# Moving the weight transfers, GpSimd's weight splits and one V bias in a gated attention and mixture-of-experts block

### Which function is being tuned?

```python
x = x + jnp.tanh(g_xattn[0]) * _L0_xattn_ref(_layernorm(x), ctx_1024, ctx_1024, ...)  # 16 heads of 8 columns
x = x + jnp.tanh(g_ffn[0]) * _L0_ffn_ref(_layernorm(x), Wg, W1, b1, W2, b2, W3, b3)   # 16 experts
x = x + jnp.tanh(g_xattn[1]) * _L1_xattn_ref(_layernorm(x), ctx_1024, ...)            # one head of 128
x = x + jnp.tanh(g_ffn[1]) * jnp.tanh(_layernorm(x) @ W @ A1 @ A2 + bias)

# the experts: sigmoid scores; the 2 best of 4 groups, then the 4 best experts in them
for e in range(16):
    we = jnp.sum(weights * (indices == e), axis=-1)
    h = jax.nn.silu(x2 @ W1[e].T + b1[e]) * (x2 @ W3[e].T + b3[e])
    y = y + (h @ W2[e].T + b2[e]) * we[:, None]
```

### Which lines change?

The first weight transfer is issued ahead of the first Q rows of half 1 and the second after the maxima of sequence 0; the other four follow the maxima of sequences 1 to 4 (before: transfers 0 to 5 followed those of 1 to 6). GpSimd does all 16 splits before the root of half 0's norm 2 (before: 10 splits, the root, then 6). It no longer waits for the normalised rows there. The bias of the first V's second half comes after split 4 (before: after split 1). The bias of the second V is added in the expert loop, in two operations behind the weightings 17 and 19 (before: right after the last split).

```diff
             for n in range(3):
                 for part in range(3):
                     place_rows(n, part)
+            load_weights(0)
             place_rows(3, 0)
             place_maxima(0)
+            load_weights(1)
             for part in (1, 2):
                 place_rows(3, part)
             place_maxima(1)
-            load_weights(0)
+            load_weights(2)
             sp.dma_start(b2_sb[:, :], b2).then_inc(b2_in, 16)
             sp.dma_start(bcol[:, :, :], b_cols).then_inc(bcol_in, 16)
             for b in range(2, B):
                 place_maxima(b)
-                if b <= len(CHUNKS):
-                    load_weights(b - 1)
+                if b + 1 < len(CHUNKS):
+                    load_weights(b + 1)
...
             add_bias(0, 0)
             for e in range(E):
                 split_w(e)
-                if e == 1:
+                if e == 4:
                     add_bias(0, 1)
-                if e == SPLITS_FIRST - 1:
-                    root(2, 0)
-                    pool.wait_ge(xn_ready, norm_count(2, 0))
-            for h in range(HALVES):
-                add_bias(1, h)
+            root(2, 0)
...
                 if u == 1:
                     root(2, 1)
                     pool.wait_ge(xn_ready, norm_count(2, 1))
+                if u in (E + 1, E + 3):
+                    add_bias(1, (u - E) // 2)
```

More of the change, by code:

```diff
@@ L68 @@
 CHUNKS = ((0, 2), (2, 5), (5, 8), (8, 11), (11, 14), (14, 16))
-SPLITS_FIRST = 10
 STARTED = 2
```

### Where does the old version spend its time?

The page is one execution under the profiler, slowest core; times in us unless marked ns, Lnnn a source line. Parts: engine busy times, 40 slices in busy tenths (PEclk is TensorE's granted clock), DMA queues, the critical chain, the costliest instruction groups (busy, mean ns, idle before and its releaser), DMA issues.

```text
span 184.8 us, 3229 instructions
## 1 busy us (share of the span) xinstructions
PE 164.3 (89%) x1050; PEld 104.6 (57%) x1050; DVE 128.5 (70%) x336; ACT 94.2 (51%) x186; POOL 86.3 (47%) x89
## 2 busy tenths in 40 slices
PE   7657998898898959999999999999999999678973
PEld 2212545444465525535788767778888878355632
DVE  6674489888885892226668798866697767499951
ACT  3235257777776514232456855556646475625230
POOL 8245020499937970223455364646658554132110
PEclk9996999999999555555799999999999999969985
DMA  4967714554430000322133233173434410000011
GB/s 136 297 172 202 200 36 108 150 187 136 129 90 1 4 0 23 98 59 57 60 87 123 78 119 108 34 202 127 126 112 128 133 60 4 0 0 0 0 57 57
DMA packets 12175, 17.08 MB, mean 92 GB/s; under 512 B 1744, under 2 KB 7008, under 8 KB 12160
## 3 DMA queue, kind: packets, MB, share of 16 engines
q1 hardware_dynamic: 12160, 16.89, 31.3%
HBM read 13.09 MB, written 0.59 MB: 74 GB/s over the span
## 4 chain that ended last, share of the span: by engine, by line
PE 57%; DVE 22%; ACT 6%; issue 5%; POOL 3%; DMA 3%; SPq 1%; POOLq 0%; DVEq 0%; ACTq 0%
PE ps L703 8%; PE ps L705 7%; PE ps L704 7%; PE ps L730 4%; DMA x<-x 3%; PE ps L773 3%; POOL stage L433 3%; PE ps L823 3%; PE ps L826 3%; PE ps L824 3%; DVE ps L1047 2%; PE ps L682 2%; PE ps L651 2%; DVE xn L956 2%; DVE negm L1111 2%
## 5 line engine op out<-in xcount | busy, mean ns | idle before, releaser
L433 POOL TENSOR_TENSOR stage<-stage,web_sb 128x512 f32<-128x512 f32 x32 | 41.3, 1292 | 45.1 <-ACT stage L513 32.3
L1039 DVE TENSOR_TENSOR hl<-ps,hh 128x512 fp32r<-128x512 f32 x32 | 22.1, 691 | 19.5 <-ACT hh L502 19.2
L513 ACT ACTIVATE stage<-ps,bcol 128x512 f32<-128x512 f32 x32 | 22.0, 688 | 19.0 <-PE ps L705 17.4
L703 PE MATMUL ps<-xh,wh 128*128 128x512 f32 x64 | 29.4, 459 | 0.5 <-DVE hl L1039 0.4
L502 ACT ACTIVATE hh<-ps 128x512 fp32r<-128x512 f32 x32 | 19.1, 597 | 17.2 <-DVE ps L1047 16.9
L705 PE MATMUL ps<-xh,wl 128*128 128x512 f32 x64 | 27.1, 424 | 0.0
L704 PE MATMUL ps<-xl,wh 128*128 128x512 f32 x64 | 27.0, 422 | 0.0
L1111 DVE TENSOR_REDUCE negm<-ps 128x4 f32<-128x512 f32 x32 | 21.5, 683 | 7.8 <-PE ps L730 7.2
L1047 DVE SCALAR_TENSOR_TENSOR ps<-ps,bcol,stage 128x512 f32<-128x512 f32 x32 | 24.1, 754 | 2.7 <-POOL stage L433 2.6
L535 ACT ACTIVATE pe<-ps 128x512 f32<-128x512 f32 x32 | 19.0, 596 | 7.2 <-PE ps L757 5.7
L378 POOL TENSOR_TENSOR rstd<-var_eps,minus_half 128x4 f32<-128x4 f32 (+1 forms) x10 | 8.9, 891 | 23.1 <-DVE var_eps L951 23.1
(11 more groups left out here) (135 smaller groups left out, 264.9 us busy)
## 6 DMA issues: line engine op xcount, KB each, us to landing
web_sb<-web_dram SPq DMA_DIRECT2D x30, 256.0 KB, 3.3
w_raw<-w_big SPq DMA_DIRECT2D x4, 576.0 KB, 3.9
ks<-parts SPq DMA_DIRECT2D x12, 128.0 KB, 2.4
qs<-parts SPq DMA_DIRECT2D x12, 128.0 KB, 2.4
w_raw<-w_big SPq DMA_DIRECT2D x2, 384.0 KB, 4.4
wb<-w_b SPq DMA_DIRECT2D x1, 528.0 KB, 6.7
x<-x SPq DMA_DIRECT2D x2, 256.0 KB, 4.4
ctx_sb<-ctx_t SPq DMA_DIRECT2D x2, 256.0 KB, 5.3
```

Source lines behind the costliest of these rows:

```text
L433: pool.tensor_tensor(sw[:, u % SRING, :], sw[:, u % SRING, :], web[:, u % WEB, :], ALU.mult).then_inc(sw_done, 1)
L513: act.activation(sw[:, u % SRING, :], ps[:, a_bank(u), :], ACT.Silu, bias=bcol[:, u % E, 0:1]).then_inc(s_done, 1)
L703: pe_.matmul(ps[:, bank, :], wh[:, e, cols], xh[:, half(h)], start=True, stop=False)
L1039: dve.tensor_tensor(hl[:, u % HRING, :], ps[:, c_bank(u), :], hh[:, u % HRING, :].bitcast(F32), ALU.subtract).then_inc(lo_done, 1)
```

### What were the times without the change?

| | before |
|---|---|
| median of 3 runs | 185.11 us (184.99 to 186.15) |
| the profiled execution's own time | 186.62 us |
| its span in the profile | 184.8 us |
| TensorE busy | 164.3 us (89%) |
| VectorE busy | 128.5 us (70%) |
| ScalarE busy | 94.2 us (51%) |
| GpSimd busy | 86.3 us (47%) |
| mean granted clock of TensorE | 0.883 of full speed |
| chain that ended last | PE 57%, DVE 22%, ACT 6%, issue 5%, POOL 3%, DMA 3% |

### Faster or slower?

The edit saved 3.1% of the run time.

The changed kernel takes 180.19 us, the median of four runs (178.39 to 181.59). The kernel before, in four runs beside it, takes 185.05 us (184.84 to 186.15). The ratio is 0.969, with a 95% interval of 0.961 to 0.978: 2.2 to 3.9% faster.

What follows compares the result with a forecast made beforehand. From 57 to 70 us one chain of small VectorE operations, half 0's routing, was taken to bound the kernel, slowed by GpSimd's SBUF accesses. 185.1 - 3.1 (gain) + 0.4 (costs) = 182.4 us, range 180.6 to 184.4.

Steps and rivals of the forecast that it cites:

- The routing shrinks by 3.1 us: Half 0's routing, 57 to 70 us: emptying GpSimd there was to save about 3.1 us, all on the chain.
- Comparing each operation with the same one in half 1: Half 0's routing: L992, L1000 and L1023 were to give back 0.83 + 0.57 + 0.41 = 1.8 us.
- the estimate from its element count, 0.2 us: L1017 in half 0's routing: 64 elements per partition like L1023, so about 0.5 of its 0.72 us should go.
- the prediction's sentence that L984, L985, L993 and L1001 are together 0.8 us longer than in half 1: Half 0's routing: these four operations were said to exceed their half 1 times by 0.8 us, counted as gain.
- The root is late by up to 0.5 us and the maxima slip: Before the routing: splits end at 53.5 to 54.5 us, root 0 to 0.5 us late, sequence 1's maxima some tenths.
- both sooner than forecast: Weight transfers: the first was to land at 26 to 27 us, the second at about 31.
- the forecast's way to a loss, a late second transfer: Second transfer late or delaying Q rows and maxima; scores and root wait 3 us or more: 186.0 us.
- The costs of 0.4 us in the sum: Costs together, listed for the late root, held-back maxima and free loop biases: 0.4 us added to the time.
- The two biases in the expert loop cost nothing: Expert loop: the two biases were to find idle time of GpSimd and cost nothing.
- the clock only as a way for the change to lose: In the 186.0 us case, scores and root wait and TensorE stays longer at its low clock; over 1% slower: 0.06.
- the forecast's 2.7 us: Whole kernel: the forecast's net gain, from 185.1 - 3.1 + 0.4 = 182.4 us.

### Why was the prediction right in direction and too cautious in size?

**The main cause.** The changed kernel is faster first because GpSimd no longer works beside the routing of half 0, a chain of small VectorE operations on the critical path. With TensorE's clock at full speed in both, the routing took 8.89 us with GpSimd's splits and bias beside it and 5.57 us without. In the profiled executions it took 8.73 and 5.56 us. With the last six splits alone put back, it was 7.92 us again, and the kernel took 186.8 us. Transfers that arrive earlier make the order possible; with the order undone they brought nothing. The rest of the gain is TensorE's clock, below.

**The routing shrinks by 3.1 us: right.** It shrank by 3.17 us. Comparing each operation with the same one in half 1, where GpSimd is mostly idle, gave the sizes of most of them: L992 fell from 1.04 to 0.23 us, L1000 from 0.74 to 0.17, L1023 from 0.63 to 0.23. For two operations half 1 was no yardstick, because there too they ran beside GpSimd. L1017 took 0.70 us in half 1; the estimate from its element count, 0.2 us, was right (0.18). L993 took 1.20 us in half 1, beside a multiplication of GpSimd, and only 0.41 in half 0:

```profile
100.63 1.20 DVE L993 TENSOR_TENSOR cmp_a<-cmp_a,cmp_b 128x64 f32<-128x64 f32 x1
```

```profile
100.41 1.34 POOL L433 TENSOR_TENSOR stage<-stage,web_sb 128x512 f32<-128x512 f32 x1 [0.80 <-ACT stage L513]
```

So the prediction's sentence that L984, L985, L993 and L1001 are together 0.8 us longer than in half 1 is not what the rows say: there they take 1.87 us together, against 1.67 in half 0. The 0.8 us comes out if L993 is put at the 0.22 us of its undisturbed neighbours, and that is what was gained (1.67 to 0.90 us).

**The root is late by up to 0.5 us and the maxima slip: wrong, and small.** The first split began at 24.5 us and the first one on the second transfer at 29.6, both sooner than forecast, and the splits ended at 53.3 us. The root began at 53.97 us against 54.21 before, and the attention ran 0.24 us earlier. So the forecast's way to a loss, a late second transfer, did not come about. The costs of 0.4 us in the sum had the wrong address and, by luck, about the right size, as the next point shows.

**The two biases in the expert loop cost nothing: wrong.** They cost 0.4 us at product 20 and 0.3 us at product 31. From product 16 to 31, all five profiled executions with the biases in the loop took 34.3 us, and the three without them 34.0 or 34.1 us. GpSimd was idle for about 0.8 us in each turn there, but each bias takes 1.29 us and stands between two weightings, the second of which then comes late for VectorE.

**The step that failed: the sum had no term for the clock of TensorE.** The prediction added up 3.1 us of gain and 0.4 us of cost, and named the clock only as a way for the change to lose. In the profiled executions the clock was at half for about 31 us around the routing before, and for about 10 us after. TensorE is the limit at the start of the expert loop at that clock (before, the chain of waits runs on TensorE alone from 74.0 us until the clock is back): the stages from the weights to product 7 shrank by 3.8 us, of which 0.6 us was given back up to product 16. Two runs put a price on the clock without the change in GpSimd's order. Twenty-three unused matmuls in the waits of the kernel before kept its clock high there and brought it to 178.8 us, 4.6 us below the 183.3 of the kernel before beside it. Nine of them in the changed kernel brought 180.9 down to 175.5 us. So of the 6.4 us between the two profiled spans about 2.9 are the direct effect (3.17 in the routing less 0.3 for the biases), about 3.2 lie in the stages that the clock decides, and 0.3 in the scatter of start and end. The direct part is close to the forecast's 2.7 us. The medians differ by 4.9 us; if the direct part is the same 2.9 us in them, about 2.0 us are left for the clock, and this is an estimate, because the clock of the kernel before is on record there for the profiled execution alone.

**What stays open.** How much of the clock's part the change itself earns, and how much was luck, was not settled. The change shortened a wait of TensorE, but the clock does not follow that alone. The changed kernel ran once with 27 us at half clock around the routing (183.26 us), the kernel before ran in the later sets with mean clocks from 0.883 to 0.937, and the changed kernel with only the splits put back had 0.89 in all four executions. At the highest mean clocks that both had without added matmuls, 0.93 to 0.94, the kernel before took 181.05 us at its best and the changed kernel 179.1 us. At about 0.908 both took the same, 183.2 to 183.3 us; a mean does not say where in the kernel the clock was low, so neither pair prices the change. In the later set the gain was 1.8% (0.3 to 3.3%) instead of 3.1%. In that one execution with the low clock the change also earned less, 2.0 us in the routing, since an update of x there waits for TensorE.

### What carries over to other kernels?

When a chain of small VectorE operations is on the critical path, compare each one with the same operation where GpSimd is idle. If a 0.2 us operation takes 0.7 to 1.0 us and ends with the GpSimd instruction beside it, it is waiting for that instruction, and such work is best finished before the chain begins. Check that the operation taken as a yardstick is itself undisturbed: one of them here took 1.20 us. When a wait of TensorE gets shorter, put a price on its clock as well, as a range: the microseconds at half clock behind the wait were worth 3.2 us here, as much as the wait itself, and they differ from one execution to the next. Work put into an engine's idle time can cost time where each idle gap is shorter than the instruction, as 1.29 us in gaps of 0.8 us did here.

### What did the runs show that had not been expected?

- Matmuls whose results nobody uses, put where TensorE waits, made both kernels faster: 23 of them took the kernel before from 183.3 to 178.8 us, and nine took the changed one from 180.9 to 175.5 us. Nine in the kernel before left a wait of 2.08 us open, and the clock fell in it.
- The same program had its clock fall at about 60 us in one execution and at about 66 us in another, with the work up to there the same; the executions took 183.26 and 180.14 us. In the five microseconds before 60 us TensorE was busy for 4.09 us in both.
- The hold works both ways. In the changed kernel, GpSimd's copy that ran from 31.12 us took 1.50 us instead of 0.50 while VectorE combined two SBUF tensors of 1024 elements per partition, an operation that ran from 30.65 to 32.26 us:

```profile
31.12 1.50 POOL L411 CAST wh<-w_raw 128x384 fp32r<-128x384 f32 x1
```
